# Routed experts ranked by their number of slots, with weights loaded by rank, in an adaLN + ternary FFN + MoE kernel

## The chip, the cores and the metric

One Trainium2 chip, one core. The metric is device microseconds of one execution: 803.56 us is the median of 3 runs (801.94 to 804.44) of the kernel before.

## What is computed

Two residual blocks on x of 16 batches x 256 tokens x 512 channels (4096 tokens). The change touches the second alone, a mixture of experts behind a causal depthwise convolution of 16 taps:

```python
def _L1_ffn_ref(x, Wr, We, be):
    logits = jnp.einsum('bsd,de->bse', x, Wr)
    w, sel = jax.lax.top_k(logits, 2)
    w = jax.nn.softmax(w, axis=-1)
    gate = jnp.einsum('bsk,bske->bse', w, jax.nn.one_hot(sel, 8, dtype=w.dtype))
    for e in range(8):
        out = out + gate[..., e:e + 1] * (jnp.einsum('bsd,df->bsf', x, We[e]) + be[e])
    return out
...
x = x + _L1_ffn_ref(_L1_cond_ref(x, cond_2048[:, None, :]), L1_ffn_Wr, L1_ffn_We, L1_ffn_be)
```

## The kernel before

The first block is done in 32 tiles of 128 tokens, then the convolution as 32 groups of matmuls (`conv(r)`), 16 for the first eight batches (the first half of z) and 16 for the last eight. ScalarE evicts each into ZS, and z goes to DRAM (`z_scratch`) in three column parts per half (`store_z`): 1024 and 512 B per row and then 520 B with the gates. `z_out[h]` counts their landings, 16 each. For the second half, SP stores part 0, and ScalarE parts 1 and 2, the last one behind the last eviction.

Meanwhile VectorE works out the routing. Each of the 8192 assignments (4096 tokens, 2 experts each) gets a place in a list that is sorted by expert and padded to whole slots of 128 rows. MT = 71 slots is the most there can be. By a one-hot product on PE (`table`) it becomes the tables IDG (row to gather, per slot) and IDS (row to add to), and VectorE writes the per-slot tables TEXP (expert), TPLC (where its weights lie in SBUF) and FLAG. VectorE tells of them by `slots_done` 1 (FLAG, TEXP, TPLC), 2 (IDG) and 3 (IDS). `v(...)` is an instruction behind which VectorE waits for its own completion.

Then `over_slots` runs over the 71 slots on every engine, each with its own `slot` function:
- POOL gathers the 128 rows of slot m + 6 from `z_scratch` (`gather`, L950) into a ring of seven ZR, then adds slot m to `out` by an indirect DMA (`scatter`, L959). A gather of the first LATE = 2 slots waits for `z_free`; from slot LATE on all of z has to have landed (`z_out[1] >= 49`).
- PE turns the rows of slot m + 1 (`turn_r`, L2130) and does slot m as 12 matmuls (L2148): high part by high part, by low part, and low by high.
- ScalarE copies the turned rows as the high part ZH (`z_high`, L1291) and scales the result YS by the gate (L1302). VectorE forms the low part ZL (`z_low`, L1770, with the gate SG at L1773) and adds the bias to the result (YS, L1789).
- SP reads from a table how many earlier scatters must have landed before slot m may be scattered (`rows_of`, four table reads per slot) and releases it by `rows_free`.

The lookahead (slot m + 1 in slot m) is broken at m + 1 == LATE: there turn, ZH and ZL of slot LATE stand behind slot LATE - 1.

The weights of an expert are 1 MB, loaded by SP as four DMAs of 256 KB (`load_expert`, L669) into WRAW, split by ScalarE (`high`, L1252) and VectorE (`low`, L1630) into W2. The experts are taken in order of number, and since an expert may have only one slot, slot m < 8 waits for the weights of expert m (`w_low`). The load order on SP is: experts 1 and 0 after the first half of z has landed, 2 after `conv` 27, 3 to 7 once all of z has landed, with 4 and later behind `high` of an expert four before it. The place of an expert in SBUF is `where[e]`.

Of the kernel before, what the change touches and what calls it, by code (L numbers as in the profile page):

```python
# [24 lines left out]
P = 128  # L25
# [7 lines left out]
def adaln_ffn_moe(nc, x, cond, taps, rms_w, WkT, WoT, gamma, beta, w1T, w2T, w3T, Wr, We, be, out):  # L33
# [36 lines left out]
    LATE = 2  # L70
# [9 lines left out]
    with ctx:  # L80
# [139 lines left out]
        assert 2 * where[1] * NEXP == a_h  # L220
# [3 lines left out]
        BEB = place("BEB", 2 * (where[1] + 1) * NEXP, [P, E, D])  # L224
# [60 lines left out]
        TE, BND = place("TE", a + E, [P, E]), place("BND", a + 2 * E, [P, E + 1])  # L285
        STA, END = BND[:, 0:E], BND[:, 1:E + 1]
# [172 lines left out]
        def _(sp):  # L459
# [258 lines left out]
        def _(pool):  # L718
# [221 lines left out]
            pool.wait_ge(slots_done, 2)  # L940
# [30 lines left out]
        def _(act):  # L971
# [323 lines left out]
            def slot(m, i, _):  # L1295
                if m + 1 < MT and m + 1 != LATE:
                    z_high(m + 1, (i + 1) % UN)
                if m == 0:
                    high(2)
# [5 lines left out]
                if m + 3 < E:  # L1305
                    high(m + 3)
# [5 lines left out]
        def _(dve):  # L1312
# [359 lines left out]

            def gates(h):
# [40 lines left out]
            dve.wait_ge(route_p, 8)  # L1714
            v(nc.vector.scalar_tensor_tensor(out=HEND[:], in0=STA[0:1, :], scalar=float(P),
                                             in1=bank[5][0:1, CH // 2:CH // 2 + NR].rearrange("p (e n) -> p e n", n=NT)[:, :, OB - 1],
                                             op0=ALU.mult, op1=ALU.add))
            v(nc.vector.memset(HSTEP[:], 0.0))
            v(nc.vector.tensor_tensor(HSTEP[:, 0:E - 1], HEND[:, 1:E], HEND[:, 0:E - 1], ALU.subtract))
            v(nc.vector.tensor_tensor(HSUM[:], GE[:, 0:UN, :], HSTEP[:].rearrange("p (o e) -> p o e", o=1).broadcast_to([1, UN, E]), ALU.mult))  # L1720
# [473 lines left out]
```

## Time and profile before

| | us |
|---|---|
| median of 3 runs | 803.56 (801.94 to 804.44) |
| profiled execution, its own time | 803.42 |
| span of the profiled execution | 801.7 |
| PE busy in the span | 730.2 (91%) |
| VectorE busy | 519.1 (65%) |
| ScalarE busy | 457.5 (57%) |
| POOL busy | 498.0 (62%) |
| chain that ended last: PE | 79% |
| chain: DMA | 9% |
| chain: SP's queue | 4% |

The execution's own time is 1.7 us more than the span from its first to its last instruction. The chain that ended last is followed back from the last instruction; shares of it tell what each engine held up. In the page's 40 slices of 20 us, PE's digit is 9 in all but nine: the first four, the one from 441 us (6), the three from 521 to 581 us (7, 5, 7) and the last (4).

### The profile page before, as it was taken

How to read it: one execution, taken by the hardware profiler on the slowest of the kernel's cores; microseconds unless marked ns; L12 is line 12 of the kernel's file. 1: busy time of each engine (PE TensorE's matmuls, PEld its weight loads, DVE VectorE, ACT ScalarE, POOL GpSimd, SP SyncE). 2: the span in 40 equal slices, each digit the busy share in tenths (PEclk: the TensorE clock that was granted, in tenths of full speed). 3: DMA queues.
4: the chain of work that ended last, by engine and by line, in shares of the span. 5: the costliest groups of instructions: out<-in, count | busy, mean ns of one | idle time of the engine just before them, and what ended most of it. 6: DMA issues, size and time to landing. Idle time of an engine off the chain costs nothing.

```text
span 801.7 us, 13519 instructions
## 1 busy us (share of the span) xinstructions
PE 730.2 (91%) x3847; PEld 484.5 (60%) x3888; DVE 519.1 (65%) x768; ACT 457.5 (57%) x743; POOL 498.0 (62%) x762
## 2 busy tenths in 40 slices
PE   7188999999999999999999699975799999999994
PEld 3033455555555555655555499963578888888883
DVE  1798888888898888488866145673654444454442
ACT  2887877877787787477766223652534333433331
POOL 1376788787777778477742220012778887887873
PEclk9689999999999999899999898986999999999998
DMA  9997358777866666477576666998969988988883
GB/s 347 401 331 208 91 118 164 133 149 142 168 138 149 149 134 143 94 139 158 108 120 119 106 98 159 251 276 194 258 122 167 161 155 165 161 158 157 156 155 40
DMA packets 232251, 133.08 MB, mean 166 GB/s; under 512 B 181011, under 2 KB 197395, under 8 KB 231027
## 3 DMA queue, kind: packets, MB, share of 16 engines
q1 hardware_dynamic: 211650, 93.98, 50.1%
q0 software_dynamic: 15904, 35.48, 24.0%
q10 hardware_dynamic: 4624, 2.77, 1.7%
q8 instruction: 33, 0.54, 0.3%
q14 instruction: 40, 0.32, 0.1%
HBM read 75.49 MB, written 37.82 MB: 141 GB/s over the span
## 4 chain that ended last, share of the span: by engine, by line
PE 79%; DMA 9%; SPq 4%; ACT 2%; DVE 2%; POOL 2%; issue 2%; POOLq 0%; ACTq 0%; DVEq 0%
PE PS L2148 22%; PE PS L1964 13%; PE PS L1934 13%; PE PS L1951 13%; PE PS L2021 6%; PE PS L2130 3%; PE PS L1988 3%; DMA WRAW<-in_We 3%; SPq L547 2%; DMA z_scratch<-ZS 2%; DMA stage<-in_w1T 2%; PE PS L1997 2%; PE PS L1979 2%; DMA X<-in_x 1%; ACT JUNKW L981 1%
## 5 line engine op out<-in xcount | busy, mean ns | idle before, releaser
L2148 PE MATMUL PS<-W,ZH 128*128 x568 | 185.7, 408 | 8.9 <-DVE ZL L1770 8.9
L950 POOL DMA_INDIRECT ZR<-z_scratch,IDG x71 | 78.5, 1105 | 96.7 <-DVE IDG L1738 61.5
L959 POOL DMA_INDIRECT out_x<-YS,IDS x71 | 112.6, 1586 | 41.1 <-issue 21.1
L1302 ACT ACTIVATE YS<-YS,SG 128x512 f32<-128x512 f32 x71 | 51.4, 724 | 140.6 <-DVE YS L1789 140.6
L1934 PE MATMUL PS<-W,QyT 128*128 128x512 bf16 x498 | 122.6, 386 | 2.2 <-ACT QyT L1050 0.9
L1951 PE MATMUL PS<-W,QyT 128*128 128x512 bf16 x499 | 120.7, 380 | 3.5 <-DVE W L1342 2.0
L2148 PEld LDWEIGHTS PS<-W,ZH 128*128 128x128 f32 x568 | 103.6, 192 | 29.2 <-issue 10.7
L1770 DVE TENSOR_TENSOR ZL<-PS,ZH 128x512 fp32r<-128x512 f32 x71 | 49.2, 693 | 102.2 <-ACT ZH L1291 102.2
L1964 PE MATMUL PS<-W,QT 128*128 128x512 bf16 x498 | 113.9, 379 | 0.8
L2148 PE MATMUL PS<-W,ZL 128*128 x284 | 113.2, 399 | 0.0
L1078 ACT ACTIVATE SG<-PS,sm 128x1024 f32<-128x1024 f32 x64 | 71.3, 1114 | 57.1 <-PE PS L1934 56.5
L1464 DVE TENSOR_TENSOR H<-SG,PS 128x1024 f32<-128x1024 f32 x64 | 78.0, 1218 | 20.2 <-PE PS L1951 15.7
L1951 PEld LDWEIGHTS PS<-W,QyT 128*128 128x128 bf16 x512 | 49.9, 98 | 64.7 <-issue 5.2
L1934 PEld LDWEIGHTS PS<-W,QyT 128*128 128x128 bf16 x512 | 50.5, 100 | 58.7 <-issue 7.5
L1964 PEld LDWEIGHTS PS<-W,QT 128*128 128x128 bf16 x512 | 50.2, 98 | 54.4 <-issue 0.9
L1084 ACT CAST Qh<-Ih 128x1024 bf16<-128x1024 int16 x64 | 66.7, 1043 | 25.0 <-DVE Ih L1478 24.6
L1470 DVE TENSOR_REDUCE sm<-H 128x1 f32<-128x1024 f32 x64 | 78.0, 1218 | 1.8
L2021 PE MATMUL PS<-BD,XW 128*128 128x128 f32 x512 | 63.9, 288 | 7.3 <-DMA BD<-taps_scratch 7.1
L1092 ACT ACTIVATE SG<-H 128x1024 f32<-128x1024 f32 x64 | 67.8, 1060 | 0.0
L1789 DVE TENSOR_TENSOR YS<-PS,BEB 128x512 f32<-128x512 f32 x71 | 49.1, 691 | 28.2 <-PE PS L2148 28.2
L2021 PEld LDWEIGHTS PS<-BD,XW 128*128 128x128 f32 x512 | 62.2, 203 | 8.3 <-DMA BD<-taps_scratch 7.8
L2148 PEld LDWEIGHTS PS<-W,ZL 128*128 128x128 f32 x284 | 54.4, 192 | 12.5
(280 smaller groups left out, 1131.2 us busy)
## 6 DMA issues: line engine op xcount, KB each, us to landing
X<-in_x SPq DMA_DIRECT2D x8, 1024.0 KB, 7.4
out_x<-X SPq DMA_DIRECT2D x32, 256.0 KB, 2.5
WRAW<-in_We SPq DMA_DIRECT2D x32, 256.0 KB, 10.6
ST<-out_x SPq DMA_DIRECT2D x28, 256.0 KB, 3.9
XR<-in_x SPq DMA_DIRECT2D x24, 256.0 KB, 4.5
stage<-in_w1T SPq DMA_DIRECT2D x4, 1024.0 KB, 15.0
stage<-in_w2T SPq DMA_DIRECT2D x4, 1024.0 KB, 11.9
stage<-in_w3T SPq DMA_DIRECT2D x4, 1024.0 KB, 18.0
```

The costliest lines, as they stand in the source:

```text
L950: pool.indirect_dma_start(ZR[m % UZ][:, 0:ZW].bitcast(I32), None, z_d, bass.IndirectOffsetOnAxis(IDG[:, m:m + 1].bitcast(U32), 0)) \
L959: pool.indirect_dma_start(x1_d, bass.IndirectOffsetOnAxis(IDS[:, m:m + 1].bitcast(U32), 0), YS[m % UN][:], None, bounds_check=TOK - 1, oob ...
L1078: nc.scalar.activation(SG[c][:], GP.rearrange("p a c -> p (a c)"), ACT.Silu, scale=OG[n % 2]).then_inc(silu_done, 1)
L1084: nc.scalar.copy(Qh[:, half], Ih[:, half]).then_inc(qh_done, 1)
L1092: nc.scalar.activation(SG[c][:], H[n % 2][:, half], ACT.Square, scale=FF ** -0.5, accum_out=(HSB if c else HSA)[n % 2]).then_inc(hsq_done, 1)
L1464: nc.vector.tensor_tensor(H[n % 2][:, half], SG[c][:], UP[c].rearrange("p a c -> p (a c)"), ALU.mult) \
L1470: nc.vector.tensor_reduce(HMC[n % 2][:, c:c + 1], H[n % 2][:, half], AX.X, ALU.max, apply_absolute_value=True).then_inc(hmc_done, 1)
L1934: i = nc.tensor.matmul(GP[:, a, :], QyT[t][:, k, :], W12[:, k, o:o + CH], start=(k == 0), stop=(k == KD - 1))
L1951: i = nc.tensor.matmul(UP[c][:, a, :], QyT[t][:, k, :], W12[:, k, o:o + CH], start=(k == 0), stop=(k == KD - 1))
L1964: i = nc.tensor.matmul(DN, QT[t][:, k, :], W3[:, k, :], start=(k == 0), stop=(k == KF - 1))
L2021: x = nc.tensor.matmul(bank[r % 4][:, P * i:P * i + P], rows, BD[:, GI * g + i, :, 1 - part, :], start=(part == 0), stop=(part == 1))
L2148: x = nc.tensor.matmul(bank[i], zz[i % 2][:, k, :], W2[:, bass.ds(q, 1), part, k, :].rearrange("p o d -> p (o d)"), start=(k == 0 and n == ...
```

## The change

Experts are ranked on the chip by their number of slots (more slots first, and at equal numbers the lower expert first). The slots are laid out by rank, and weights, places in SBUF and semaphores go by rank. Rank r cannot start before slot 8r, since r experts with at least as many slots stand ahead of it and at least 64 slots are filled or padded. So slot m waits for weights only where m is a multiple of 8. SP loads rank 0 when the ranking is known (a register from the table PERM gives the expert), rank 1 behind the releases of the first gathers, and ranks 2 to 7 one DMA per slot inside `rows_of`, in slots 8r - 15 to 8r - 12. `high` of rank r >= 2 moves to slot 8r - 5 and `low` of rank r >= 1 to slot 8r - 3. LATE becomes 4: four gathers may start on the first half of z, each if its flag says that its rows lie there. `slots_done` has four steps: PERM, then the three as before.

```diff
-    LATE = 2
+    LATE = 4
...
-        where = [5, 9, 6, 7, 4, 0, 2, 1]
+        where = [9, 5, 6, 7, 4, 0, 2, 1]
...
-            def load_expert(e):
-
-                if e >= E // 2:
-                    sp.wait_ge(wh_done, e - E // 2 + 1)
-                for k in range(KD):
-                    sp.dma_start(WRAW[e][:, k, :], bass.AP(We.tensor, (e * D + P // NJ * k) * D, [[D, P // NJ], [NI * D, NJ], [1, D]])) \
-                        .then_inc(w_in[1][e % (E // 2)], 16)
+            def load_expert(r, k):
+
+                if r >= E // 2 and k == 0:
+                    sp.wait_ge(wh_done, r - E // 2 + 1)
+                rows = We[bass.ds(of_rank[r], 1), :, :].rearrange("o (j k a) d -> k (o a) j d", j=NJ, k=KD)
+                sp.dma_start(WRAW[r][:, k, :], rows[k]).then_inc(w_in[1][r % (E // 2)], 16)
...
-            load_expert(1)
-            sp.wait_ge(conv_done, NG + 7)
-            load_expert(0)
+            sp.wait_ge(slots_done, 1)
+            of_rank = [sp.value_load(PERM[0:1, r:r + 1], min_val=0, max_val=E - 1) for r in range(E)]
+            for k in range(KD):
+                load_expert(0, k)
             sp.sem_inc(z_out[1], 1)
             sp.wait_ge(z_done, NG + SPLIT[1])
             store_z(sp, 1, 0)
-            sp.wait_ge(conv_done, NG + 11)
-            load_expert(2)
-            sp.wait_ge(slots_done, 1)
+            sp.wait_ge(slots_done, 2)
             halves = [sp.value_load(FLAG[0:1, m:m + 1], min_val=1, max_val=49) for m in range(LATE)]
             for half in halves:
                 sp.wait_ge(z_out[1], half)
                 sp.sem_inc(z_free, 1)
-            sp.wait_ge(conv_done, 2 * NG)
-            sp.wait_ge(tab_done, NK // CC)
-            sp.wait_ge(first_done, 1)
-            sp.wait_ge(z_out[1], 49)
-            for e in range(3, E):
-                load_expert(e)
+
+            sp.wait_ge(conv_done, NG + 7)
+            for k in range(KD):
+                load_expert(1, k)
...
                 sp.sem_inc(rows_free, 1)
+                r, k = (m + 15) // E, (m + 15) % E
+                if m == 1:
+                    sp.wait_ge(conv_done, 2 * NG)
+                    sp.wait_ge(tab_done, NK // CC)
+                    sp.wait_ge(z_out[1], 49)
+                if 2 <= r < E and k < KD:
+                    load_expert(r, k)
...
-                if m == 0:
-                    high(2)
+                if (m + 5) % E == 0 and m + 5 >= 2 * E and m + 5 < E * E:
+                    high((m + 5) // E)
...
-                if m + 3 < E:
-                    high(m + 3)
...
-            v(nc.vector.tensor_tensor_scan(END, MROW[:, 0, 1:E + 1], TE[:], 0.0, ALU.mult, ALU.add))
+            v(nc.vector.scalar_tensor_tensor(out=KEY[:], in0=TE[:], scalar=float(E), in1=IOE[:, 0, :], op0=ALU.mult, op1=ALU.subtract))
+            v(nc.vector.tensor_tensor(AHEAD[:], inner(KEY), outer(KEY), ALU.is_gt))
+            v(nc.vector.tensor_tensor(AHEADT[:], AHEAD[:], inner(TE), ALU.mult))
+            v(nc.vector.tensor_reduce(FIRST[:], AHEADT[:], AX.X, ALU.add))
...
+            v(nc.vector.tensor_reduce(RANK[:], AHEAD[:], AX.X, ALU.add))
...
+            nc.vector.tensor_scalar(PERM[:], PERMN[0:1, :], float(E), None, ALU.add).then_inc(slots_done, 1)
...
+                if q in (1, 2):
+                    counts_by_rank(4 * q - 4)
+                    counts_by_rank(4 * q - 2)
...
-            v(nc.vector.tensor_tensor(HTOP[:, 0:UN], HTOP[:, 0:UN], IOSF[0:1, 1:UN + 1], ALU.is_lt))
+            v(nc.vector.tensor_scalar(HTOP[:, 0:UN], IOSF[0:1, 1:UN + 1], float(P), CBYR[0:1, 0, OB - 1:OB], ALU.mult, ALU.is_gt))
             v(nc.vector.tensor_scalar(FLAG[:], HTOP[:, 0:UN], 48.0, 1.0, ALU.mult, ALU.add))
...
-            low(1)
...
+                if (m + 3) % E == 0 and m + 3 < E * E:
+                    low((m + 3) // E)
...
-                if m + 2 < E:
-                    low(m + 2)
...
-                if m < E:
-                    pe.wait_ge(w_low, m + 1)
+                if m % E == 0 and m < E * E:
+                    pe.wait_ge(w_low, m // E + 1)
```

`inner` and `outer` broadcast an 8-element row along the other axis of an 8 x 8 square; `counts_by_rank(r)` multiplies the running counts of all experts by the one-hot ISR of ranks r and r + 1 and sums, two instructions with 512 elements a partition. CBYR[0, 0, 15] is the number of rows of rank 0 in the first half.

SP, from the store of part 0 of the second half of z (ZS_75) to the first weights behind the releases of the gathers. WRAW_128 and up are the places of expert (now rank) 0, 1, ... Before:

```order
L374 DMA z_scratch<-ZS_75 2048x1x256 [waits z_done]
L669 DMA WRAW_130<-in_We 128x1x512 [waits conv_done]
L669 DMA WRAW_130<-in_We 128x1x512 x3
L688 TENSOR_LOAD FLAG [waits slots_done]
L688 ISA x2
L688 TENSOR_LOAD FLAG
L688 ISA x2
L669 DMA WRAW_131<-in_We 128x1x512 [waits z_out1,first_done,tab_done,conv_done]
```

Now:

```order
L385 DMA z_scratch<-ZS_75 2048x1x256 [waits z_done]
L697 TENSOR_LOAD FLAG [waits slots_done]
L697 ISA x2
L697 TENSOR_LOAD FLAG
L697 ISA x2
L697 TENSOR_LOAD FLAG
L697 ISA x2
L697 TENSOR_LOAD FLAG
L697 ISA x2
L680 ISA [waits z_out1,conv_done]
L680 DMA WRAW_129<-in_We 128x1x512
```

The four DMAs of expert 2 stood ahead of the flags and the weights of expert 3 waited for all of z. Now four flags are read, rank 1's weights (WRAW_129) stand behind the four waits on `z_out[1]`, and rank 0's stand ahead of the store.

ScalarE, from the last eviction of z on. Before:

```order
L1236 COPY ZS_75<-PS 128x16x32 [waits conv_done] x3
L374 DMA z_scratch<-ZS_75 2048x1x130 [waits z_done,gates_in]
L1252 CAST W_127<-WRAW_129 128x2048 [waits w_in1_1]
L1291 CAST ZH_140<-PS 128x512 [waits trz_done]
L1291 CAST ZH_141<-PS 128x512 [waits trz_done]
L1252 CAST W_127<-WRAW_130 128x2048 [waits w_in1_2]
L1302 ACTIVATE YS_136<-YS_136,SG_214 128x512 [waits gate_done,bank_read]
L1252 CAST W_127<-WRAW_131 128x2048 [waits w_in1_3]
```

Now:

```order
L1249 COPY ZS_75<-PS 128x16x32 [waits conv_done] x3
L385 DMA z_scratch<-ZS_75 2048x1x130 [waits z_done,gates_in]
L1265 CAST W_127<-WRAW_129 128x2048 [waits w_in1_1]
L1304 CAST ZH_140<-PS 128x512 [waits trz_done]
L1304 CAST ZH_141<-PS 128x512 [waits trz_done]
L1315 ACTIVATE YS_136<-YS_136,SG_225 128x512 [waits gate_done,bank_read]
L1304 CAST ZH_140<-PS 128x512 [waits exp_done,trz_done]
L1315 ACTIVATE YS_137<-YS_137,SG_226 128x512 [waits gate_done,bank_read]
```

The splitting of rank 1's weights stays ahead of the first ZH, and its place in the program is unchanged; the third and the fourth have left this stretch.

VectorE in slots 5 and 6, where ZL_142 is that of slot 6, YS_137 the result of slot 5. Before (in slot 5, with `low` of expert 7 behind the result of the slot):

```order
L1770 TENSOR_TENSOR ZL_142<-PS,ZH_140 128x512 [waits exp_done,zh_done]
L1773 TENSOR_SCALAR SG_216<-KSL,ZR_151 128x1
L1789 ISA [waits exp_done,y_out1]
L1789 TENSOR_TENSOR YS_137<-PS,BEB 128x512
L1630 TENSOR_TENSOR W_127<-WRAW_135,W_127 128x2048 [waits wh_done]
L1770 TENSOR_TENSOR ZL_143<-PS,ZH_141 128x512 [waits exp_done,zh_done]
L1773 TENSOR_SCALAR SG_217<-KSL,ZR_145 128x1
L1789 ISA [waits exp_done,y_out2]
```

Now:

```order
L1804 TENSOR_TENSOR ZL_142<-PS,ZH_140 128x512 [waits exp_done,zh_done]
L1807 TENSOR_SCALAR SG_227<-KSL,ZR_151 128x1
L1641 TENSOR_TENSOR W_127<-WRAW_129,W_127 128x2048 [waits wh_done]
L1824 ISA [waits exp_done,y_out1]
L1824 TENSOR_TENSOR YS_137<-PS,BEB 128x512
L1804 TENSOR_TENSOR ZL_143<-PS,ZH_141 128x512 [waits exp_done,zh_done]
L1807 TENSOR_SCALAR SG_228<-KSL,ZR_145 128x1
L1824 ISA [waits exp_done,y_out2]
```

`low` (WRAW_129, rank 1) moved from behind the result YS of a slot to ahead of it, and the seven of them stand in slots 5, 13, ... 53.

## Rows read from the trace of the kernel before

**Rows 1.** Windows: us; busy us (instructions) per engine; PE clock, DMA share, GB/s.

```profile
510.00:520.00 10.00, 10.00 (x104) 10.00 (x104) 6.15 (x7) 8.59 (x45) 0.00 (x0) 1.00 1.01 319
550.00:560.00 10.00, 2.23 (x8) 1.43 (x8) 0.81 (x3) 2.99 (x3) 3.00 (x4) 0.51 1.03 261
600.00:640.00 40.00, 40.00 (x203) 33.14 (x202) 19.63 (x38) 14.76 (x25) 32.37 (x26) 1.00 0.91 166
```

**Rows 2.** The chain that ended last, 526 to 583 us: start us, us, what.

```profile
532.78 14.16 DMA z_scratch<-ZS
...
548.91 7.22 DMA WRAW<-in_We
...
556.16 1.91 ACT W L1252
...
581.54 0.59 ACT ZH L1291
...
582.15 0.70 DVE ZL L1770
```

**Rows 3.** Timeline of PE: start us, us, line, operation, count, idle before it.

```profile
544.41 0.78 PE L2153 MATMUL PS<-IDF,BEFF 128*1 128x71 f32 x10
...
560.02 1.22 PE L2148 MATMUL PS<-W,ZH 128*128 x2 [1.50 <-DVE ZL L1770]
...
564.62 0.60 PE L2130 MATMUL PS<-IDF,ZR 128*128 128x128 f32 x4
...
576.21 0.73 PE L2148 MATMUL PS<-W,ZH 128*128 x2 [1.46 <-DVE ZL L1770]
...
582.98 0.72 PE L2148 MATMUL PS<-W,ZH 128*128 x2 [3.30 <-DVE ZL L1770]
...
587.77 0.71 PE L2148 MATMUL PS<-W,ZH 128*128 x2
...
645.29 0.71 PE L2148 MATMUL PS<-W,ZH 128*128 x2
...
648.50 0.70 PE L2148 MATMUL PS<-W,ZH 128*128 x2
```

**Rows 4.** Timeline of VectorE, at 583 us and in the body.

```profile
583.54 2.28 DVE L1630 TENSOR_TENSOR W<-WRAW,W 128x2048 fp32r<-128x2048 f32 x1
585.74 0.68 DVE L1770 TENSOR_TENSOR ZL<-PS,ZH 128x512 fp32r<-128x512 f32 x1
...
644.61 0.27 DVE L1773 TENSOR_SCALAR SG<-KSL,ZR 128x1 f32<-128x1 f32 x1
645.24 0.69 DVE L1789 TENSOR_TENSOR YS<-PS,BEB 128x512 f32<-128x512 f32 x1 [0.37 <-PE PS L2148]
647.20 0.69 DVE L1770 TENSOR_TENSOR ZL<-PS,ZH 128x512 fp32r<-128x512 f32 x1 [1.26 <-ACT ZH L1291]
```

**Rows 5.** DMA of 470:500, of 515:535, weights' issues and landings, queue q1 of 564:583.

```profile
z_scratch<-ZS SPq DMA_DIRECT2D x1, 1040.0 KB, 8.0
...
DMA packets 4494, 5.63 MB, mean 281 GB/s; under 512 B 208, under 2 KB 3044, under 8 KB 4491
...
L669 SPq DMA_DIRECT2D WRAW<-in_We x32: 537/602/2547, 508.2 to 561.1; - x32
...
DMA to landing us min/median/max: 3.7/10.6/18.6
...
q1 hardware_dynamic: 1381, 2.50, 48.5%
```

**Rows 6.** Timeline of ScalarE in the body.

```profile
645.97 0.72 ACT L1302 ACTIVATE YS<-YS,SG 128x512 f32<-128x512 f32 x1 [2.00 <-DVE YS L1789]
```

**Rows 7.** Timeline of POOL.

```profile
582.30 1.59 POOL L959 DMA_INDIRECT out_x<-YS,IDS  x1 [2.39 <-SPq L709]
584.19 2.49 POOL L950 DMA_INDIRECT ZR<-z_scratch,IDG  x1 [0.30 <-issue]
...
588.88 0.99 POOL L950 DMA_INDIRECT ZR<-z_scratch,IDG  x1 [0.30 <-issue]
```

More of the change, by code:

```diff
@@ L216, in adaln_ffn_moe @@
         NR = NT * E
-        where = [5, 9, 6, 7, 4, 0, 2, 1]
+        where = [9, 5, 6, 7, 4, 0, 2, 1]
         W2 = place("W2", 0, [P, 11, 2, KD, D], F32R)
         WRAW = [place(f"WRAW{e}", (2 * where[e] + 1) * NEXP, [P, KD, D]) for e in range(E)]
-        assert 2 * where[1] * NEXP == a_h
+        assert 2 * where[0] * NEXP == a_h
         YS = [place(f"YS{i}", 6 * NEXP + D * i, [P, D]) for i in range(UN)]
@@ L223, in adaln_ffn_moe @@
         ZL = [place(f"ZL{i}", 6 * NEXP + D * (UN + 2 + i), [P, KD, P], F32R) for i in range(2)]
-        BEB = place("BEB", 2 * (where[1] + 1) * NEXP, [P, E, D])
+        BEB = place("BEB", 2 * (where[0] + 1) * NEXP, [P, E, D])
         a = a_T + RING * D
@@ L269, in adaln_ffn_moe @@
         BEFI, BEFF = place("BEFI", a + 16, [P, UN], I32), place("BEFF", a + 16 + 8, [P, UN + 1])
-        HEND, HSTEP, HTOP = (place(n, a + 32 + 8 * i, [1, E]) for i, n in enumerate(("HEND", "HSTEP", "HTOP")))
-        HSUM = place("HSUM", a + 56, [1, UN, E])
-        assert a + 56 + UN * E <= a_s + 8 * D + 2 * NR
+        HTOP = place("HTOP", a + 32, [1, E])
+        assert a + 32 + E <= a_s + 8 * D + 2 * NR
+        a = a_s + 8 * D
+        AHEAD, AHEADT = (place(n, a + NR + NR // 2 + E * E * i, [P, E, E]) for i, n in enumerate(("AHEAD", "AHEADT")))
+        CPART = place("CPART", a, [P, 2, NT, E])
+        CBYR = place("CBYR", a + 2 * NR, [P, E, NT])
+        a += 3 * NR
+        ISR, ISRT = (place(n, a + E * E * i, [P, E, E]) for i, n in enumerate(("ISR", "ISRT")))
+        a += 2 * E * E
+        RANK, TER, PERMN, CODE, CODE0 = (place(n, a + E * i, [P, E]) for i, n in
+                                         enumerate(("RANK", "TER", "PERMN", "CODE", "CODE0")))
+        PERM = place("PERM", a + 5 * E, [1, E], I32)
+        assert 2 * E * E + 6 * E <= NR
         a = a_s + 8 * D + 6 * NR
@@ L955, in scatter @@
                 if m == 0:
-                    pool.wait_ge(slots_done, 3)
+                    pool.wait_ge(slots_done, 4)
                 pool.wait_ge(ys_done, m + 1)
@@ L1671, in _, with inner, outer @@
             v(nc.vector.tensor_tensor(P2[:], P1[:], EX[:], ALU.mult))
+            def inner(t, n=P):
+                return t[0:n, :].rearrange("p (o e) -> p o e", o=1).broadcast_to([n, E, E])
+            def outer(t, n=P):
+                return t[0:n, :].rearrange("p (e o) -> p e o", o=1).broadcast_to([n, E, E])
             def gates(h):
@@ L1696, in _, with counts_by_rank @@
             v(nc.vector.scalar_tensor_tensor(out=SLB[:], in0=MTI[:], scalar=-float(P), in1=POS[:], op0=ALU.mult, op1=ALU.add))
+            v(nc.vector.tensor_reduce(RANK[:], AHEAD[:], AX.X, ALU.add))
+            v(nc.vector.tensor_tensor(ISR[:], IOSF[:, 0:E].rearrange("p (r o) -> p r o", o=1).broadcast_to([P, E, E]), inner(RANK), ALU.is_equal))
+            v(nc.vector.tensor_tensor(ISRT[0:1], ISR[0:1], inner(IOE[:, 0, :], 1), ALU.mult))
+            v(nc.vector.tensor_reduce(PERMN[0:1, :], ISRT[0:1], AX.X, ALU.add))
+            nc.vector.tensor_scalar(PERM[:], PERMN[0:1, :], float(E), None, ALU.add).then_inc(slots_done, 1)
+            dve.wait_ge(route_p, 8)
+            v(nc.vector.memset(CODE[0:1, E - 1:E], 0.0))
+            v(nc.vector.tensor_tensor(CODE[0:1, 0:E - 1], PERMN[0:1, 1:E], PERMN[0:1, 0:E - 1], ALU.subtract))
+            v(nc.vector.tensor_tensor(CODE[0:1, :], CODE[0:1, :], STEP[:], ALU.add))
+            v(nc.vector.tensor_scalar(CODE0[0:1, 0:1], PERMN[0:1, 0:1], float(E * where[0] + E), None, ALU.add))
+            v(nc.vector.tensor_tensor(ISRT[:], ISR[:], inner(TE), ALU.mult))
+            v(nc.vector.tensor_reduce(TER[:], ISRT[:], AX.X, ALU.add))
+            v(nc.vector.tensor_tensor_scan(END, MROW[:, 0, 1:E + 1], TER[:], 0.0, ALU.mult, ALU.add))
+            def counts_by_rank(r):
+                two = slice(r, r + 2)
+                v(nc.vector.tensor_tensor(CPART[:], ISR[:, two, :].rearrange("p r (o e) -> p r o e", o=1).broadcast_to([P, 2, NT, E]),
+                                          bank[5][:, CH // 2:CH // 2 + NR].rearrange("p (o e n) -> p o n e", o=1, n=NT).broadcast_to([P, 2, NT, E]),
+                                          ALU.mult))
+                v(nc.vector.tensor_reduce(CBYR[:, two, :], CPART[:], AX.X, ALU.add))
             gates(1)
@@ L1715, in _ @@
[L1715 to L1720, printed above, removed]
@@ L1731, in _ @@
+            v(nc.vector.tensor_scalar(TPLC[:], TEF[:], 1.0 / E, 0.5 / E - 0.5, ALU.mult, ALU.add))
+            nc.vector.scalar_tensor_tensor(out=TEXP[:], in0=TPLC[:], scalar=-float(E), in1=TEF[:], op0=ALU.mult, op1=ALU.add).then_inc(slots_done, 1)
             dve.wait_ge(tab_done, NK // CC)
```

31 lines of the change are left out of this document (12 added, 19 removed).

## Prediction

> **What bounds the kernel now.** I read the busy time by stretch first. From 600 us on PE is busy 40.00 of 40 us, between 550 and 560 us 2.23 of 10 [rows 1]. So the last stage, 71 slots of routed rows through the experts, is bound by PE in its body, and has holes at its start. The chain of waits names them in order [rows 2]: the last store of z takes 14.16 us to land (532.78 to 546.94), SP then issues the fourth expert's weights, the last of them lands 7.22 us later, ScalarE splits them (`high`), and the loads of four more experts follow. At 582.98 slot 6 starts, and no wait is left on the chain until the last slots. The matmuls of slot 7 start at 587.77 [rows 2, 3]. A slot in the body takes 3.2 us (645.29 to 648.50, [rows 3]).
>
> My sum compares the start of slot 7 in both kernels, then what comes behind it. Everything before about 528 us I cost at nothing: the ranking adds some twelve small VectorE operations and eight of 512 elements (about 0.7 us each, as the 128x512 rows in [rows 4], so 5.6 together), and takes out nine, one of them of 0.7 us. VectorE is idle there for almost 4 of 10 us (6.15 busy from 510 to 520, [rows 1]), as it waits for PE's conv and table matmuls, which keep PE busy throughout and set the time of the gathers. If that cover were too small, the gathers would start later by what is left, but they aren't on the new path.
>
> **Does the fourth gather belong to the first half?** This is the step on which the rest hangs. Slot m is released early if (m+1)*128 rows of rank 0 lie in batches 0 to 7. I counted the routing by running the reference on its inputs: assignments per expert 908, 1009, 1172, 958, 1097, 1048, 1084, 916, so 8, 8, 10, 8, 9, 9, 9, 8 slots. Rank 0 is expert 2, with 472 of its rows in the first half. 384 fits and 512 doesn't. So flags 0 to 2 are 1 and flag 3 is 49: SP blocks on `z_out[1] >= 49`, until the last store of z has landed, and the weights of rank 1 stand behind that wait on SP. On ScalarE `high(1)` stands ahead of the first `z_high`, as before, so no slot at all starts until rank 1 has landed and is split. Before, slots 0 and 1 ran at 540 to 548.
>
> **Start of slot 0.** The last store of z is issued by ScalarE behind the last eviction, at 532.78 in both. Its landing is bounded below by the same store of the first half, which met little else: 8.0 us [rows 5], so 540.8; above by today's 546.94. Two experts' weights (2.1 MB) are gone from the queues ahead of it and one gather (0.26 MB) comes, at 281 GB/s [rows 5] 6.5 us less. That would go below the lower bound, so I take a value near it, 542. From there the old chain repeats [rows 2]: 9.2 us until the weights have landed and `high` starts (546.94 to 556.16; 32 weight DMAs landed in 3.7 to 18.6 us, median 10.6, [rows 5], which is the spread of this term), 1.8 for `high`, 0.6 from ZH to ZL (581.54 to 582.15), 0.8 from ZL to the matmuls (582.15 to 582.98, [rows 2, 3]). Slot 0 starts at 542 + 12.4 = **554.4**.
>
> **Slots 0 to 6.** Seven slots at 3.2 are 22.4 us. PE has been nearly idle for 20 us, so the clock is at its low level, as in 550 to 560 (0.51 of full speed, close to the 1.2 GHz level, [rows 1]): slot 2 before took 4.6 us (560.02 to 564.62) against 2.8, so +1.8. The five narrow matmuls behind slot 0 cost 0.7 (0.78 in [rows 3]). The slot at which the lookahead is broken moves from 2 to 4. Before, it lay in a wait for a gather; now its gather is there and the break is bare. Its length by the steady chain: YS at 645.24, next ZL at 647.20, plus 0.83 gives matmuls at 648.03 where they would have started at 645.29: +2.7 [rows 3, 4]. Then the first `low` inside the body, in slot 5: +1.3 (next part). Slot 7 starts at 554.4 + 22.4 + 1.8 + 0.7 + 2.7 + 1.3 = 583.3, which is **4.5 us earlier** than 587.77.
>
> **The lows.** `low(1)` to `low(7)` now stand in slots 5, 13, ... 53, behind z_low(m+1) and ahead of the YS of the slot. A low holds VectorE for 2.20 us until the next operation starts (583.54 to 585.74, [rows 4]). In the steady cycle it would start as SG ends, at 644.8, so YS goes from 645.24 to 647.0, 1.76 late. ScalarE's YS and ZH and then ZL follow it (645.24 to 647.20) [rows 4], and ZL has a margin of only 648.50 - 0.83 - 647.20 = 0.47 us. PE stands still for 1.3 us. Six lows lie behind slot 7: **+7.7 us**. Before, all seven lay in stretches that waited for weights anyway. `high` (1.9 us) fits into the 2.0 us in which ScalarE waits for VectorE in each slot [rows 2, 6] and costs nothing; if it didn't, it would be the same kind of stall. POOL runs 0.99 + 1.59 us and twice 0.3 of issue per slot [rows 7], 3.18 of 3.2, so it has no room of its own, but each stall of PE gives it room.
>
> Row and rule on that: the gather at 584.19, which starts inside a low, takes 2.49 instead of 0.99 us, and the scatter at 582.30, during which a low starts at 583.54, does not slow that low (2.28) [rows 4, 7]. The Trainium skill, page SBUF — State Buffer, section Who interferes with whom, says that a VectorE instruction with two SBUF inputs and a GpSimd one that reads SBUF exclude each other, and that the second one to issue blocks fully. By this rule, the trace agrees on the gather; by the second half lows would also wait for POOL, which is rival 4. The sum goes by the row.
>
> **Weights in the body.** Six experts' weights (four DMAs of 256 KB each) are issued by SP in slots 1 to 4, 9 to 12 and so on, and are due 7 slots later. SP does four table reads per slot, which today fit into 3.2 us. An issue adds 0.6 (the median of 32, [rows 5]) in half of the slots, and SP runs ahead of POOL, since the landings it waits for are those of about seven slots earlier. I take nothing; if its reads filled the whole slot, it would be late by 2.4 us per expert. On the queues a weight packet takes 48.5% of 16 x 19 us / 1381 = 0.107 us [rows 5], so an expert (512 packets) takes 3.4 us of all engines, in 25.6 us where they are 9% idle (0.91, [rows 1]), 2.3 us. It is too much by 1.1, but the gathers run six slots ahead and the scatters have about 5 us, so I take nothing and keep it as rival 3.
>
> **Sum.** -4.5 + 7.7 = +3.2 us. The tail behind PE's last slot is the same, since the last rank is expert 7 as now. The profiled execution took 803.42 us, 0.14 under the median of the runs shown, 803.56; 803.42 + 3.2 is **806.6 us**. What a measurement here can tell from no change is about 0.3%, 2.4 us, so 806.6 is slower by just over it.
>
> **Rivals.**
> 1. *The lows cost nothing* (ends faster). If ZL could be early enough, or a queue hid the late YS, 7 x 1.3 = 9.0 us go: 797.6. For it: VectorE is busy only half of the body. Against: ZL waits for ZH at each slot, [rows 4] show 1.26 us idle before it, so the four engines form one chain with 0.47 us of play. Decides at a stall under 0.4 us per low. Chance 0.12.
> 2. *SP is not held* (the flag comes out as 1, or rank 1's weights are early). SP would issue at about 528, as the table is done, the weights land at the median 10.6 after 2.6 of issue, slot 0 starts at about 545: 9.6 us less, 797.0. The count (472 against 512) speaks against it. Chance 0.05.
> 3. *The queues fill up*: 1.1 us per expert is added up over six and shows on PE: at most +6.6, 813. Chance 0.09.
> 4. *The port*: each low is held until POOL's running scatter ends, about 1.1 us (its 1.59 less what has passed): 7 x 1.1 = +7.7, 814. The row at 583.54 is against. Chance 0.05.
> The forecast itself has 0.69. Its own range is 802 to 811: -3.5 if weights land in 5.7 us instead of 9.2, +4.9 if the store takes as long as now, +1.8 if the 2.3 us of standstill at slot 4 bring the clock down again (a standstill of 3.3 ahead of 582.98 did, as that slot took 4.8 us to 587.77; one of 1.46 at 576.21 did not, [rows 3], and 2.3 is a little nearer to it).
>
> **Numbers.** Faster: rivals 1 and 2 and a sliver of the forecast, 0.18. Same (801.1 to 805.9): the lower part of the forecast, 0.28. Slower: the rest and rivals 3 and 4, 0.54. The range, 798 to 812.5, reaches into rival 1 and stops short of rivals 2 and 4.
>
> **What would show it.** In the changed profile: three gathers near 529 to 534 and the fourth behind the landing of z; weights of rank 1 issued right behind it; no expert matmul before 550; slot 0 at about 554; a gap of nearly 3 us between slots 3 and 4; seven gaps of 1.3 us in PE, eight slots apart, each released by ZL. Wrong if expert matmuls run at 545 (step on the flag), if the seven gaps are missing (the lows), or if gaps released by y_out or a gather appear in the body (queues).

## Result and the profile of the changed kernel

The changed kernel took 810.83 us (median of 5 runs, 809.26 to 811.92), the kernel before 803.56 (801.94 to 806.06) beside it: a ratio of 1.0084, 95% interval [1.0065, 1.0103], so 0.8% slower, clear of the noise. The profiled execution took 809.53 us with a span of 807.7, 6.1 us and 6.0 more than before.

Windows of the changed kernel, the first, third and last answering to [rows 1]. Columns: window, its length, then busy us (instructions) of PE, PEld, VectorE, ScalarE and POOL, then PE clock, DMA share, GB/s:

```profile
510.00:520.00 10.00, 10.00 (x105) 10.00 (x104) 9.69 (x14) 8.76 (x49) 0.00 (x0) 1.00 0.90 306
540.00:550.00 10.00, 1.09 (x4) 0.71 (x4) 0.00 (x0) 0.00 (x0) 3.78 (x4) 0.50 0.89 211
550.00:560.00 10.00, 4.65 (x11) 3.69 (x12) 1.65 (x4) 2.87 (x3) 0.00 (x0) 0.51 0.27 77
570.00:580.00 10.00, 7.94 (x35) 6.28 (x34) 3.04 (x6) 2.66 (x5) 5.13 (x4) 0.83 0.80 161
600.00:640.00 40.00, 37.90 (x189) 31.05 (x188) 22.47 (x38) 17.41 (x26) 30.82 (x24) 1.00 0.93 194
```

Two things changed in kind. Between 540 and 550 us nothing runs but the four matmuls in which PE turns the rows of slot 1, and POOL's gathers, and in the body PE is busy 37.90 of 40 us, where it was busy all of them. Its start, in the chain of waits, answers to [rows 2]:

```profile
533.39 10.11 DMA z_scratch<-ZS
...
543.73 0.55 SPq L680
...
545.92 6.16 DMA WRAW<-in_We
552.10 1.90 ACT W L1265
554.00 0.49 ACT ZH L1304
554.52 0.70 DVE ZL L1804
555.22 0.13 issue
555.35 5.12 PE PS L2181 x12
```

The last store of z lands at 543.5, SP then issues rank 1's weights, the last of them lands at 552.1, and slot 0 starts at 555.35. PE's timeline from there, answering to [rows 3]:

```profile
555.35 1.22 PE L2181 MATMUL PS<-W,ZH 128*128 x2 [10.42 <-DVE ZL L1804]
...
560.40 0.78 PE L2186 MATMUL PS<-IDF,BEFF 128*1 128x71 f32 x10
...
561.53 0.71 PE L2181 MATMUL PS<-W,ZH 128*128 x2
...
570.33 1.03 PE L2163 MATMUL PS<-IDF,ZR 128*128 128x128 f32 x8
573.42 1.11 PE L2181 MATMUL PS<-W,ZH 128*128 x2 [2.06 <-DVE ZL L1804]
...
574.76 1.05 PE L2181 MATMUL PS<-W,ZH 128*128 x2
...
578.22 0.71 PE L2181 MATMUL PS<-W,ZH 128*128 x2
...
586.02 0.72 PE L2181 MATMUL PS<-W,ZH 128*128 x2 [1.18 <-DVE ZL L1804]
...
612.84 0.72 PE L2181 MATMUL PS<-W,ZH 128*128 x2 [1.05 <-DVE ZL L1804]
639.70 0.72 PE L2181 MATMUL PS<-W,ZH 128*128 x2 [1.06 <-DVE ZL L1804]
```

The duration of a pair of matmuls tells the clock: 0.62 to 0.72 us at the high level, 1.05 to 1.22 at the low one (the window from 550, in which slot 0 starts, shows a granted clock of 0.51, the level of 1.2 GHz). Slot 0 runs at the low level, and so does slot 4, behind the break of the lookahead (the window from 570 shows a mean clock of 0.83). Slots 7, 15, 23 and on start behind a standstill, 26.8 us apart, where eight slots took 25.5. What makes it, on VectorE and POOL, answers to [rows 4] and [rows 7]:

```profile
530.50 2.29 DVE L1641 TENSOR_TENSOR W<-WRAW,W 128x2048 fp32r<-128x2048 f32 x1
...
607.87 2.28 DVE L1641 TENSOR_TENSOR W<-WRAW,W 128x2048 fp32r<-128x2048 f32 x1
610.07 0.68 DVE L1824 TENSOR_TENSOR YS<-PS,BEB 128x512 f32<-128x512 f32 x1
612.01 0.69 DVE L1804 TENSOR_TENSOR ZL<-PS,ZH 128x512 fp32r<-128x512 f32 x1 [1.26 <-ACT ZH L1304]
```

```profile
531.07 2.83 POOL L963 DMA_INDIRECT ZR<-z_scratch,IDG  x1 [62.29 <-DVE IDS L1782]
534.20 0.95 POOL L963 DMA_INDIRECT ZR<-z_scratch,IDG  x1 [0.30 <-issue]
535.46 0.95 POOL L963 DMA_INDIRECT ZR<-z_scratch,IDG  x1 [0.30 <-issue]
543.79 0.94 POOL L963 DMA_INDIRECT ZR<-z_scratch,IDG  x1 [7.39 <-SPq L700]
...
607.80 1.59 POOL L972 DMA_INDIRECT out_x<-YS,IDS  x1 [0.30 <-issue]
609.69 1.31 POOL L963 DMA_INDIRECT ZR<-z_scratch,IDG  x1 [0.30 <-issue]
```

The low stands ahead of YS, and YS, ScalarE, ZL and PE follow late. ScalarE waits for it, answering to [rows 6]:

```profile
605.85 0.73 ACT L1315 ACTIVATE YS<-YS,SG 128x512 f32<-128x512 f32 x1 [1.99 <-DVE YS L1824]
...
610.78 0.72 ACT L1315 ACTIVATE YS<-YS,SG 128x512 f32<-128x512 f32 x1 [3.74 <-DVE YS L1824]
```

The weights land sooner than in [rows 5], 5.5 us in the median where it was 10.6. The 24 DMAs that are now issued one per slot took 5.7 us in the median, and the four of rank 1, issued together at 543.73, took 5.3:

```profile
L680 SPq DMA_DIRECT2D WRAW<-in_We x32: 539/540/649, 513.7 to 709.9; - x32
...
DMA to landing us min/median/max: 3.4/5.5/7.4
```

So the time went into two places. The start gained only 1.75 us at slot 7 (586.02 against 587.77), and the six lows behind it cost 7.7: from slot 7 to the end of PE's last matmul it is 211.4 us where it was 203.7. The tail behind it is 10.3 us, before 10.2.

### The profile page after: what moved, and what is told of

Same layout as the page of the kernel before. It is cut to its first block, busy times and chain, and to the rows that moved or that the text cites. A ratio compares the mean times of both kernels' runs of the same rounds, so it can differ in the third digit from the quotient of the medians.

```text
span 807.7 us, 13674 instructions
## 1 busy us (share of the span) xinstructions
PE 733.6 (91%) x3888; PEld 484.6 (60%) x3888; DVE 525.3 (65%) x784; ACT 456.7 (57%) x743; POOL 494.4 (61%) x761
## 4 chain that ended last, share of the span: by engine, by line
PE 82%; DMA 5%; SPq 3%; ACT 3%; DVE 3%; issue 2%; POOL 1%; POOLq 0%; ACTq 0%; DVEq 0%
PE PS L2181 24%; PE PS L1967 14%; PE PS L1984 13%; PE PS L1997 13%; PE PS L2054 6%; PE PS L2163 3%; PE PS L2021 3%; SPq L558 2%; DMA stage<-in_w1T 2%; PE PS L2030 2%; PE PS L2012 2%; DMA z_scratch<-ZS 1%; ACT JUNKW L994 1%; DVE TMP L1349 1%; DVE ZL L1804 1%
## 5 line engine op out<-in xcount | busy, mean ns | idle before, releaser
L963 POOL DMA_INDIRECT ZR<-z_scratch,IDG x71 | 74.4, 1048 | 90.7 <-DVE IDS L1782 62.3
L1967 PE MATMUL PS<-W,QyT 128*128 128x512 bf16 x512 | 126.2, 391 | 1.0 <-ACT QyT L1063 0.5
L1984 PE MATMUL PS<-W,QyT 128*128 128x512 bf16 x512 | 121.4, 380 | 2.1 <-DVE W L1353 2.1
L1997 PE MATMUL PS<-W,QT 128*128 128x512 bf16 x512 | 116.8, 381 | 0.0
L2181 PEld LDWEIGHTS PS<-W,ZL 128*128 128x128 f32 x284 | 54.2, 191 | 12.2
```

The costliest lines, as they stand in the source:

```text
L963: pool.indirect_dma_start(ZR[m % UZ][:, 0:ZW].bitcast(I32), None, z_d, bass.IndirectOffsetOnAxis(IDG[:, m:m + 1].bitcast(U32), 0)) \
L1967: i = nc.tensor.matmul(GP[:, a, :], QyT[t][:, k, :], W12[:, k, o:o + CH], start=(k == 0), stop=(k == KD - 1))
L1984: i = nc.tensor.matmul(UP[c][:, a, :], QyT[t][:, k, :], W12[:, k, o:o + CH], start=(k == 0), stop=(k == KD - 1))
L1997: i = nc.tensor.matmul(DN, QT[t][:, k, :], W3[:, k, :], start=(k == 0), stop=(k == KF - 1))
L2181: x = nc.tensor.matmul(bank[i], zz[i % 2][:, k, :], W2[:, bass.ds(q, 1), part, k, :].rearrange("p o d -> p (o d)"), start=(k == 0 and n == ...
```

## Experiments

The theory of the prediction has three parts: SP is held by the fourth gather's flag until all of z has landed, and rank 1's weights with it; a break of the lookahead is now bare at slot 4; a low ahead of YS costs 1.3 us. To these the profile added one, the low clock at slot 4. Rivals were that the start is bound by something behind SP (the landing of z itself, or the queues), and that the lows cost by their length or through the queues or POOL. The changed kernel's ratio of 1.0084 is the mark for each run; all ratios are to the kernel before on the same chip. "Slot 0" and "end" are the first and last matmul of the experts in the profile (changed kernel: 555.35 and 797.4).

**Rank 1 ahead of the waits for z.** Two places for the same loads:

```diff
             store_z(sp, 1, 0)
+            sp.wait_ge(conv_done, NG + 7)
+            for k in range(KD):
+                load_expert(1, k)
             sp.wait_ge(slots_done, 2)
...
-            sp.wait_ge(conv_done, NG + 7)
-            for k in range(KD):
-                load_expert(1, k)
```

> The four weight DMAs of rank 1 stand right behind SP's store of part 0 of the second half of z, ahead of the four flags. Theory (SP is held by the fourth flag, and the weights of rank 1 behind it hold every slot through the first high): the weights land before the last eviction, slot 0 starts at about 540 to 541 us instead of 555.35, the fourth gather still waits for the landing of z, which is up to 2 us later (1 MB more ahead of it), and slot 3 starts at about 552. The time is 12 to 15 us less than the changed kernel's 810.8: about 797. Rival (start of the slots set by the gathers or the landing of z, not by these weights): slot 0 stays at 550 or later and less than 3 us go: 808 or more.

Measured: 792.44 us, ratio 0.9883 [0.9854, 0.9912], span 790.3. In the second run the loads stood between the third release and the fourth wait:

> The flags are read as in the changed kernel, and three gathers are released; rank 1's weights stand behind the third release and ahead of the fourth wait. Theory: it is the fourth wait alone that costs. The weights are issued at about 529 us, share the queues with three gathers and two stores of z, land at about 538 to 541, and slot 0 starts at about 541 to 544.5. The time is about 799, 10 to 13 us under the changed kernel. Rival (the flag of the third or an earlier gather is 49 already, or the four table reads hold SP): issue stays at 543, and the time at 811.

Measured: 795.66 us, ratio 0.9931 [0.9907, 0.9955], span 793.3; slot 0 at 543.3. The timeline of PE in the first of the two:

```profile
537.50 2.21 PE L2163 MATMUL PS<-IDF,ZR 128*128 128x128 f32 x8 [4.64 <-DMA ZR<-z_scratch,IDG]
540.08 1.22 PE L2181 MATMUL PS<-W,ZH 128*128 x2 [0.36 <-DVE ZL L1804]
...
554.49 1.03 PE L2163 MATMUL PS<-IDF,ZR 128*128 128x128 f32 x8
557.58 0.72 PE L2181 MATMUL PS<-W,ZH 128*128 x2 [2.06 <-DVE ZL L1804]
```

Slot 0 starts 15.3 us earlier, bound now by the rows of the first gather. In the chain of waits of that run SP's four reads of the flags (526.45 to 528.9) stand ahead of this gather, which starts at 529.97; what fewer reads would give was not tried. In the second run only the fourth wait stands no longer ahead of the loads: 12.1 us at slot 0 and 1.5% of the kernel (0.9931 / 1.0084 = 0.985), for a gather that is needed only three slots later. There the second gather's rows, landed at 542.4, bound slot 0. The break at slot 4 is as long as in the changed kernel, but in both runs slot 4 takes 3.19 us to slot 5 where it took 4.80: the clock did not fall here.

**Three early gathers.** `LATE = 3`, so no flag of 49 stands ahead of the loads:

```diff
-    LATE = 4
+    LATE = 3
```

> LATE = 3 instead of 4, all else as in the changed kernel; the fourth gather then waits on POOL for all of z, and SP for nothing. Theory: SP goes on behind the third flag, weights of rank 1 issued at about 529 us, slot 0 at 541 to 545, so 799 to 801; the break of the lookahead moves to slot 3, where it costs the same 2.7 us or is hidden by the fourth gather's landing. Rival (the four-deep start is worth something by itself): 3 us more than the run with the weights ahead of the fourth wait.

Measured: 797.53 us, ratio 0.9943 [0.992, 0.9967], span 796.1. Rank 1 is issued at 530.76, slot 0 starts at 543.59, and the break moved to slot 3, at 558.68, with a low clock behind it:

```profile
558.68 1.00 PE L2181 MATMUL PS<-W,ZH 128*128 x2 [2.06 <-DVE ZL L1804]
559.90 1.06 PE L2181 MATMUL PS<-W,ZH 128*128 x2
```

By the ratios, one gather fewer on the first half of z makes the whole change faster than the kernel before. The rival, that the four-deep start is worth something by itself, is not borne out: slot 0 starts 0.3 us behind that of the run before, and that this trace is 2.5 us longer from slot 0 to the end goes with a slot 0 that warmed up 1.1 us later and with the fall of the clock at slot 3, about 1.6. With these inputs the third gather (384 rows of rank 0 against 472) may start early and the fourth (512) may not.

**The lows.** First in four quarters behind YS, in slots 8r - 5 to 8r - 2:

```diff
-                if (m + 3) % E == 0 and m + 3 < E * E:
-                    low((m + 3) // E)
...
+                r, k = (m + 5) // E, (m + 5) % E
+                if 1 <= r < E and k < KD and m + 5 >= E:
+                    dve.wait_ge(wh_done, r + 1)
+                    j = nc.vector.tensor_tensor(W2[:, where[r], 1, k], WRAW[r][:, k, :], W2[:, where[r], 0, k].bitcast(F32), ALU.subtract)
+                    if k == KD - 1:
+                        j.then_inc(w_low, 1)
```

> Each low of ranks 1 to 7 is done in four quarters of 512 elements a partition, one behind the result YS of each of the slots 8r - 5 to 8r - 2; otherwise the changed kernel. Theory (each whole low delays YS, ZH, ZL and so PE by 1.3 us): VectorE is idle 1.26 us behind YS and a quarter takes 0.6 to 0.7, so the seven gaps of PE ahead of ZL vanish, slot starts are 3.19 us apart throughout, and 7 x 1.3 = 9.1 us go: about 801.7. Rival (the gaps come from the weights' traffic or from POOL being held by the low): the gaps stay in part, and less than 4 us go. A second rival, that a low waits for POOL, would show quarters longer than 0.8 us.

Measured: 799.25 us, ratio 0.9969 [0.9953, 0.9985], span 798.2. From slot 5 to the end PE's matmuls wait for nothing any more. Slot 0 to end took 8.5 us less than in the changed kernel; of the expected 9.1, 0.7 went to a slot 0 that warmed up later (6.86 to slot 1, where it was 6.18). VectorE has room for a quarter:

```profile
651.30 0.69 DVE L1822 TENSOR_TENSOR YS<-PS,BEB 128x512 f32<-128x512 f32 x1 [0.37 <-PE PS L2185]
651.90 0.68 DVE L1834 TENSOR_TENSOR W<-WRAW,W 128x512 fp32r<-128x512 f32 x1
653.25 0.69 DVE L1804 TENSOR_TENSOR ZL<-PS,ZH 128x512 fp32r<-128x512 f32 x1 [0.66 <-ACT ZH L1304]
```

ZL starts 1.95 us after YS, as without a quarter (645.24 to 647.20 in [rows 4]); only its idle time went from 1.26 to 0.66. Second, the whole low, but behind YS of its slot:

```diff
-                if (m + 3) % E == 0 and m + 3 < E * E:
-                    low((m + 3) // E)
                 dve.wait_ge(exp_done, m + 1)
...
+                if (m + 3) % E == 0 and m + 3 < E * E:
+                    low((m + 3) // E)
```

> The changed kernel with the whole low behind the YS of its slot instead of ahead of it. Theory of the chain: VectorE has 1.26 us idle there and ZL 0.47 us of play, the low takes 2.20, so PE stands still 2.20 - 1.26 - 0.47 = 0.5 us per low instead of 1.3; 7 x 0.8 = 5.6 us less than the changed kernel, a ratio of about 1.001. Rival: the length of the low decides and not its place, since either way one operation of the chain stands behind it; then the ratio stays at 1.008 and the steps of eight slots at 26.8 us.

Measured: 804.02 us, ratio 1.0027 [1.0011, 1.0042]. VectorE around the second of them:

```profile
608.41 0.69 DVE L1822 TENSOR_TENSOR YS<-PS,BEB 128x512 f32<-128x512 f32 x1 [0.37 <-PE PS L2181]
609.02 2.28 DVE L1641 TENSOR_TENSOR W<-WRAW,W 128x2048 fp32r<-128x2048 f32 x1
611.22 0.69 DVE L1804 TENSOR_TENSOR ZL<-PS,ZH 128x512 fp32r<-128x512 f32 x1
```

From slot 15 to 23 it is 25.94 us (612.04 to 637.98), 0.44 over 25.5, where the changed kernel had 1.3. Slot 0 to end took 5.7 us less, seven times 0.8. The stall is the chain's own sum (2.20 - 1.26 - 0.47 = 0.47); the ratio of 1.001 that I had expected is just outside the interval. The rival, that the length alone decides, is out. Queues and POOL did the same work in all three forms, and no stall of PE in them is released by a gather or a scatter, so a part for them is not seen. (One scatter, at 584.72, started inside the low of 583.05 and took 2.09 us instead of 1.59.)

**Both edits at once**, rank 1 early and the lows in quarters:

> Rank 1's weights right behind the store of part 0, and the lows in quarters behind YS: both edits of earlier runs at once. If what they take away lies in series (the start of slot 0, and seven stalls in the body), the two gains add: 15.3 and 8.4 us less than the changed kernel, a ratio to the kernel before of 0.977 to 0.98. Slot 0 at about 540, slot 4 not cold, no idle time of PE between slot 4 and the tail. Rival: with a PE that never stops, the queues or POOL (3.18 of 3.2 us per slot) become the bound once the whole body is shifted together; then gaps released by ZR or y_out appear and the ratio is 0.983 or more.

Measured: 783.79 us, ratio 0.9786 [0.9757, 0.9814], span 783.1. In the body PE is busy all of its 40 us again, with the weights in it:

```profile
600.00:640.00 40.00, 40.00 (x203) 33.14 (x202) 23.08 (x44) 17.97 (x26) 31.94 (x26) 1.00 0.95 195
```

By the ratios the two edits take 2.0% and 1.1% off the changed kernel alone, and 3.0% together: within the intervals the gains add, as effects in series do. No stall of PE is released by a gather or a scatter, so the rival (queues or POOL as the next bound) is out for this form.

**The break.** The last form with the lookahead unbroken (the three `m + 1 != LATE` and their counterparts taken out), and the same edit in the changed kernel:

```diff
-                if m + 1 < MT and m + 1 != LATE:
+                if m + 1 < MT:
                     turn_r(m + 1, (i + 1) % UN)
...
-                if m + 1 == LATE:
-                    turn_r(m + 1, (i + 1) % UN)
```

> As the run with rank 1's weights early and the lows in quarters, and the lookahead is no longer broken at slot 4: turn, ZH and ZL of slot 4 stand in slot 3 as for every other slot. The break is bare, so PE's standstill of 2.1 us and the rest of it, 2.7 us in all, go: 2.7 us less than that run, provided that the gather of slot 4, which waits for all of z, has landed by then. Rival: it has not, PE waits for ZR of slot 4 in slot 3 instead, and 0 to 1 us is gained.

> The changed kernel, and only the break of the lookahead at slot 4 is taken out. Theory of the prediction plus the clock: the break costs 2.7 us of standstill and 1.7 of low clock behind it, 4.4 us less than the changed kernel, a ratio of about 1.003. Rival: the clock falls anyway there, then 2.7 less, 1.005.

Measured: 782.15 us, ratio 0.9762 [0.9735, 0.9788], span 779.6, and 807.48, 1.0044 [1.0024, 1.0065], span 806.1. The medians lie 1.6 and, by the ratios, 3.2 us below the forms with a break, and these intervals hold both what was expected and less. The traces say it more sharply. From slot 1 to slot 5 the fastest form takes 12.81 us without the break (546.65 to 559.46) and 15.06 with it (547.82 to 562.88), so the break is 2.25, not 2.7. From slot 0 to end the changed kernel takes 238.1 without the break and 242.1 with it: 4.0 less. Of that 2.3 is the break and 0.2 a slot 0 that warmed up sooner (5.96 to slot 1, where it was 6.18), which leaves about 1.5 for the clock. Without a standstill at slot 4 there was no fall. In the changed kernel's form the stage before was 2 us later in that run's trace (the store of z issued at 535.33, in unchanged code), which is why its span shows less.

**The clock.** Throwaway matmuls of 128x128 on the identity, eight while PE waits at slot 4 (shown), then instead 32 at `m == 0`, while it waits ahead of slot 0. They add work and change no output:

```diff
+                if m == LATE:
+                    for _ in range(8):
+                        nc.tensor.matmul(bank[7][:, 0:P], IDF[:], IDF[:], start=True, stop=True)
                 pe.wait_ge(zl_done, m + 1)
```

> The changed kernel with eight matmuls of 128x128 on the identity, into a bank that nothing reads there, ahead of PE's wait for ZL at slot 4. They are added work whose result is thrown away. If the clock fell at slot 4 because PE stood still for 2.1 us there, a PE with something to do keeps it, slot 4 takes 2.8 to 3.2 us and not 4.45, and the sum is 1.3 to 1.7 us less than the changed kernel (ratio 1.0065). Rival: the fall comes from the long low clock and standstill at slots 0 to 2 or from something else, and slot 4 stays at 4.4; then the time is the same as the changed kernel's, or 0.5 more if the dummies outlast the wait.

Measured: 807.87 us, 1.0084 [1.0066, 1.0103]. The first pair of slot 4 takes 0.72 us and slot 5 follows 3.22 behind instead of 4.80: the fall is gone, though slot 0 had run at the low clock to its last pair (1.05 us).

```profile
573.61 0.72 PE L2184 MATMUL PS<-W,ZH 128*128 x2 [0.27 <-DVE ZL L1804]
...
576.83 0.70 PE L2184 MATMUL PS<-W,ZH 128*128 x2
```

But slot 0 warmed up 0.55 us later than in the changed kernel's trace (6.73 to slot 1, where it was 6.18), slot 0 to end is only 1.0 less, and the median does not show it. On the clock the theory holds; on the time the run can't tell, as an effect of 0.2% is as large as its interval.

> The changed kernel with 32 throwaway matmuls of 128x128 on the identity ahead of PE's wait for the first ZL, where PE stands still for 10.4 us before slot 0. Theory: the clock falls by idle time of PE, so with work there slot 0 runs at the high clock: 2.8 to 3.2 us instead of 5.1, and everything behind it comes 2.0 to 2.4 earlier if the fall at slot 4 does not change. At 0.22 us each at the high clock and 0.43 at the low one the dummies take 7 to 14 us, so at the long end they outlast the wait of 10.4 and cost what they run over. It is also seen whether the fall at slot 4 goes with the one at slot 0 (if a short standstill only brings it down close behind a cold start) or stays. Rival: the clock follows something else than PE's own work and slot 0 stays at 5.1.

Measured: 806.52 us, 1.0041 [1.0023, 1.006], span 803.6. The timeline of PE:

```profile
544.39 9.67 PE L2176 MATMUL PS<-IDF 128*128 128x128 f32 x64
554.98 0.72 PE L2184 MATMUL PS<-W,ZH 128*128 x2 [0.93 <-DVE ZL L1804]
...
567.85 1.03 PE L2163 MATMUL PS<-IDF,ZR 128*128 128x128 f32 x8
570.94 0.72 PE L2184 MATMUL PS<-W,ZH 128*128 x2 [2.06 <-DVE ZL L1804]
```

Slot 0 now runs at the high clock (4.1 us to slot 1 instead of 6.18), and slot 4 as well, though its standstill of 2.06 us is untouched: 3.7 us less from slot 0 to the end, 2.1 at slot 0 and 1.6 at slot 4.

**The fastest form with warm matmuls**, 20 of them ahead of the first turn, into the bank that it overwrites:

> The fastest form so far (rank 1 early, lows in quarters, no break) with 20 throwaway matmuls ahead of PE's first wait for a gathered ZR, where it stands still for 5.2 us. Theory: turns and slot 0 keep the high clock, 2.02 us for eight turns becomes 1.3 and 5.4 to slot 1 becomes 4.0: 2 us less than without them, a ratio of 0.974. Rival: the start of slot 0 is set by ZH and ZL and the weights, and what PE does ahead of it changes nothing but slot 0 itself: 1.4 less.

Measured: 784.21 us, 0.9768 [0.9737, 0.9798], the same as without them within the intervals, which also hold the expected 0.974. The trace decides: slot 0 takes 5.08 us to slot 1 where it took 5.38, so 0.3 us and neither of the expected 2 and 1.4. The dummies ran for 4.63 us, then PE stood still for 1.58 and 0.54 us until rows were gathered, and the second turn and slot 0 were at the low clock again:

```profile
539.88 0.66 PE L2167 MATMUL PS<-IDF,ZR 128*128 128x128 f32 x4 [1.58 <-DMA ZR<-z_scratch,IDG]
541.07 1.08 PE L2167 MATMUL PS<-IDF,ZR 128*128 128x128 f32 x4 [0.54 <-DMA ZR<-z_scratch,IDG]
542.02 1.22 PE L2187 MATMUL PS<-W,ZH 128*128 x2
```

It also shows one stall of 1.23 us, at 590.14, behind a YS that waited 1.99 us for a scatter to land (587.35), as SP was issuing weights (585.06). The form without dummies has no such wait in its trace. That would be the full queues of the prediction's rival 3, once, where everything else is tight; that the weights were what made this scatter land late is not shown.

## Why the prediction was right, and where its sum was off

The forecast was 806.6 us, and 810.83 was measured; the mechanism held but for the clock at slot 4, and the sum was 2.9 us short in the profiled execution (803.42 + 3.2 against 809.53). The other 1.3 us are what the changed kernel's median lies above its profiled execution. The result is near the upper end of the prediction's own range, 802 to 811, which had room for the fall of the clock.

- **The earlier part at no cost** held nearly: PE was busy throughout, VectorE had 0.3 us left in the window from 510 (9.69 busy, 6.15 in [rows 1]). The store of z was issued 0.6 us later than before. Since unchanged code moved by as much as 2 us between traces, I don't put that down to the change. The first gather started at 531.07, 2.2 us later than before; as forecast it was not on the path, since slot 0 waited for rank 1's weights.
- **The fourth flag is 49**: right, and the step on which the rest hangs. Its price is known now: loads ahead of that wait alone start slot 0 12.1 us earlier, and ahead of the flags altogether 15.3.
- **Slot 0** was to start at 554.4 and started at 555.35. The store landed 1.5 later than taken (0.6 of issue, 10.11 us of landing instead of 9.2), and from there 11.84 us passed instead of 12.4; that the two partly cancel is luck.
- **Slots 0 to 6** were to take 28.9 us and took 30.67. This is the term that was mis-sized. The step that missed is the clock at slot 4: the prediction judged that the standstill would not bring it down, and kept +1.8 only in its range; it came down and cost 1.6. Slot 0 at the low clock cost 2.3 and not 1.8: the price had been read from a slot whose last quarter was already at the high clock (its pair at 563.92 took 0.63 us). The bare break cost 2.3 and not 2.7, which happens to offset that, and the first low 1.4 and not 1.3. Together the gain at slot 7 was 1.75 us instead of 4.5.
- **The lows**: 6 x 1.3 = 7.7 forecast, 7.7 measured. The play of 0.47 us, read from one steady cycle, also gives the stall of the run with the low behind YS (0.47 worked out, 0.44 measured).
- **Weights in the body** cost nothing: the DMA share rose from 0.91 to 0.93, and no gap was released by y_out or by a gather.
- **Rivals.** That the lows cost nothing is out by the seven gaps; that SP is not held, by its wait; the queues, by the waits in the trace; the port, by the lows. The eight lows took 2.279 to 2.286 us, though seven of them started while a scatter was running (607.87 behind 607.80). The Trainium skill, page SBUF — State Buffer, section Who interferes with whom, has a VectorE instruction with two SBUF inputs and a GpSimd one that reads SBUF exclude each other, and the one that issues first decides who blocks. The gathers agree: all eight of this trace that start within a low are lengthened, to between 1.28 and 2.83 us, where every other one takes 0.94 to 1.00. The lows behind a running scatter don't agree, and there the measurement decides.

**What stays open.** The same standstill of 2.06 us at the break brought the clock down in four traces (the changed kernel, LATE = 3, the quarters alone, the low behind YS) and did not in four others (rank 1 early in its three forms with a break, and the dummies at slot 0). In the first group the last matmul pair of slot 0 was still at or near the low clock (0.89 to 1.06 us), in the second it was at the high one (0.62 or 0.63). That the two go together is shown, and so is that the fall needs the standstill, as it was gone without it and with dummies in it. Why the same standstill does it only behind a cold slot 0 is not shown: the runs don't separate slot 0's clock from what else sets these groups apart, the idle time ahead of it among it.

## What to carry to other kernels

Where one queue both releases work and issues loads, ask for each wait what stands behind it: here a wait that slot 3 needed held weights that slot 0 needed, and cost 12 us at its start. Work that is put into a steady cycle of several engines is priced by the play of the operation behind it, not by how idle its engine is; the same 2.2 us cost 1.3, 0.44 or nothing, by place and cut. A short standstill is dearer behind a cold start: price it with and without a fall of the clock, and take the idle time out if both are near.

## What the hardware did that I had not expected

- The weights' DMAs landed in 5.7 us (median) when SP issued one per slot, beside gathers and scatters in the body. In the kernel before, 20 of them, issued between 547 and 561 us, took 12.2. Spreading them cost PE nothing. That it is the spacing which shortens a landing is not shown, as rank 1's four, issued together, took 5.3.
- An instruction of VectorE with two SBUF inputs lengthens a gather that starts inside it (from 0.95 to 2.83 us at 531.07, inside the low of 530.50) and is not lengthened itself by a running scatter (2.28 us at 607.87).
- Dummies that stop 1.6 us before the real work were worth 0.3 us at slot 0: the clock was at its low level again at 541.07, after standstills of 1.58 and 0.54 us. Those that ended 0.93 before slot 0 saved 2.1 us there.
